# Regrouping the routed tokens of a transformer layer, and moving VectorE's last-batch steps ahead of the matmul units

## The chip, the core and the metric

The kernel runs on one NeuronCore of a Trainium2 chip. The core has five instruction streams that run side by side and meet at semaphores: TensorE (PE, matrix products), VectorE (DVE), ScalarE (ACT), GpSimd (POOL) and SyncE (SP, which here only issues transfers). The metric is the device time of one execution in microseconds (us), lower is better.

## What is computed

One layer on 8 batches of 512 tokens with 128 features: layer norm, causal attention with 16 heads of full 128-wide keys and queries, a projection and a residual; then layer norm, a router that gives every token its 2 best of 8 experts, the experts' gated feed-forward, a shared feed-forward for all tokens, and a residual.

```python
x = x + attention(layernorm(x))            # (8, 512, 128)
h = layernorm(x)
scores, indices = top_k(sigmoid(h @ router_w.T + bias), 2); scores /= sum(scores)
shared   = (silu(h @ Wg.T) * (h @ Wu.T)) @ Wd.T            # 256 inner features
combined = sum over e of w[t, e] * ((silu(h @ gate[e]) * (h @ up[e])) @ down[e])
x = x + shared + combined
```

## The kernel before

The program is one stream of **slots**. Slots 0 to 137 hold attention: a slot projects one (batch, head) unit, and scores an earlier one. From slot `FFN_AT` = 138 on a slot holds one feed-forward **unit**; below, slot u means the slot of unit u, counted from 0 at `FFN_AT`, so the last slots of attention have negative numbers. There are 69 units. A routed unit is two tiles of 128 rows of one expert, a shared unit is half of the inner features of one batch.

In slot u PE makes the gate and up products of unit u (`up(u)`) and then the down product of unit u-4 (`down(u-4)`), then whatever step of the last batch stands there (`after_attention`). ACT takes the silu of unit u, DVE multiplies it with the up product (L1611), ACT rounds that to half precision (L1335), DVE makes the remainder (L1614). `up(u)` waits for the multiply of unit u-3 (`DEEP` = 3), `down(u-4)` for the remainder of unit u-4. Each engine works off its slot's steps in the written order, so a step that waits holds what stands behind it on its engine.

Routed tokens are handled in three **parts** of whole batches (`SPLITS`). For each part DVE picks the experts of its tokens ("sort", 7 stages), PE counts them ("count", "rank"), DVE works out the slot of each token ("place"). Then POOL sends the rows of each tile of 128 tokens to their slots in `xs_dram` with two indirect transfers a tile (L953); SP reads the slots back transposed, four tiles (a quad, two units) at a time (L875), the first quad of a part only when all rows of the part's batches have landed; PE works through the part's units; ACT stores the results to `ys_dram` (L1339), one or two slots after the last down product; and POOL fetches them, again two indirect transfers a tile (L962), the first of a part only when all stores of the part have landed. DVE adds the two fetched rows, weighted, to the token (`combine`, `weigh_rows`, L1582), and SP stores the batch (L879). POOL's order is a plan: each send and fetch has a slot, and stands in that order in its queue.

Batch 7 ends attention last, so its steps lie among the feed-forward units: gather of its attention output (POOL), inverse of the sums ("rinv"), their spreading and the projection (PE), residual, statistics, three Newton steps and the norm (DVE), turning ("late", PE), the two half-precision copies ("late_copy"), router logits, exp (ACT), and then the last part's sort, count, rank, place and sends. `LAST_STEPS` and `LAST_PART_STEPS` give the slots.

Before the change the parts are batches 0 to 2, 3 to 5 and 6 to 7: 19, 19 and 15 units, then 16 shared units. Part 1's sort, count and rank stand in slots -11 to -3 and its 24 sends in slots 0 to 15; the last part's sort stands in slots 12 and 13, its rank and place in slot 15, its 16 sends from slot 16 on.

Of the kernel before, what the change touches and what calls it, by code (L numbers as in the profile page):

```python
# [14 lines left out]
P = 128  # L15
B, N, D = 8, 512, 128
# [17 lines left out]
GU_BOUND = 32.0 / W_BOUND ** 2  # L34
SPLITS = ((0, 12), (12, 24), (24, 32))
PARTS = len(SPLITS)
# [650 lines left out]
def body(nc, m, ctx):  # L687
# [90 lines left out]
    ys_stored = [sem(f"ys_stored{k}") for k in range(X_RING)]  # L778
    fetched = [sem(f"fetched{b}") for b in range(B)]

    zero_fills = [(g, first, min(ZERO_TILES, n - first)) for g, n in enumerate(SLOT_TILES) for first in range(0, n, ZERO_TILES)]
# [7 lines left out]
    with nc.Block() as block:  # L789

        @block.sync
        def _(sp):
# [83 lines left out]
            for b in range(B):  # L876
                sp.wait_ge(out_ready, (b + 1) * TB)
                sp.wait_ge(y_taken, taken_after(b))
                sp.dma_start(m.out[b, :, :].rearrange("(t p) d -> p t d", p=P), m.x_sb[:, seg(b, TB), :]).then_inc(out_stored, 16)  # L879
            sp.wait_ge(out_stored, 16 * B)  # L880

        @block.gpsimd
        def _(pool):
# [11 lines left out]
            for t in range(SLOTS):  # L895
# [51 lines left out]
                for g, i, k in sends_at(t):  # L947
                    if (i, k) == (SPLITS[g][0], 0):
                        pool.wait_ge(place_ready, g + 1)
                        pool.wait_ge(zero_filled, 16 * len(zero_fills))  # L950
                    if k == 0 and t > FFN_AT:
                        pool.wait_ge(gate_up, min(t - FFN_AT, UNITS_F))
                    nc.gpsimd.indirect_dma_start(out=m.xs_dram[g], out_offset=bass.IndirectOffsetOnAxis(ap=place[:, k, i:i + 1], axis=0),  # L953
                                                 in_=rows[:, i // TB % HN_RING, i % TB, :], in_offset=None).then_inc(rows_sent[i // TB], 16)
                for g, i, k in fetches_at(t):
                    if (i, k) == (SPLITS[g][0], 0):
                        for r in range(X_RING):
                            pool.wait_ge(ys_stored[r], 16 * stores_before(g, r))
# [3 lines left out]
                    nc.gpsimd.indirect_dma_start(out=yg(i)[:, k, :], out_offset=None, in_=m.ys_dram[g],  # L962
                                                 in_offset=bass.IndirectOffsetOnAxis(ap=place[:, k, i:i + 1], axis=0)).then_inc(fetched[i // TB], 16)
            for t in range(SLOTS, LAST_FETCH + 1):
                for g, i, k in fetches_at(t):
                    nc.gpsimd.indirect_dma_start(out=yg(i)[:, k, :], out_offset=None, in_=m.ys_dram[g],
                                                 in_offset=bass.IndirectOffsetOnAxis(ap=place[:, k, i:i + 1], axis=0)).then_inc(fetched[i // TB], 16)

# [383 lines left out]
        def _(dve):  # L1352
# [161 lines left out]

            def send_rows(t):
                c = sort
                for g, k in sorts_at(t):
                    t0, t1 = SPLITS[g]
# [7 lines left out]
                    else:  # L1526
# [9 lines left out]
                        else:  # L1536
# [3 lines left out]
                            else:  # L1540
                                nc.vector.tensor_tensor(picked[:, t0:t1, :], sel[:, 0, 0:T, :], s_, ALU.add).then_inc(picked_ready, 1)
                if (g := part_at("weigh", t)) is not None:
                    at = slice(*SPLITS[g])
# [41 lines left out]
            def combine(i):  # L1585
                b, r = divmod(i, TB)
                if r == 0:
                    dve.wait_ge(fetched[b], 16 * 2 * TB)
                    if not combined_first(b):
                        dve.wait_ge(y_taken, taken_after(b))  # L1590
                weigh_rows(i, 0)
                if r >= 1:
                    dve.wait_ge(half_added, i)
                    weigh_rows(i - 1, 1)
                if r == TB - 1:
                    dve.wait_ge(half_added, i + 1)
                    weigh_rows(i, 1)
# [25 lines left out]
            for t in range(SLOTS):  # L1623
# [4 lines left out]
                if group_at(t, PV_AT) is None:  # L1628
                    reduce_maxima(t)
                scale_weights(t)  # L1630
                feed_forward(t - FFN_AT)
# [44 lines left out]
```

## Time and profile before

| | |
|---|---|
| time, median of 3 runs | 702.94 us (700.42 to 703.34) |
| the profiled execution | 699.35 us, of which the span of instructions is 697.6 us |
| PE busy | 639.0 us, 92% of the span |
| DVE busy | 541.2 us, 78% |
| ACT busy | 459.9 us, 66% |
| POOL busy | 305.1 us, 44% |
| TensorE clock granted, mean | 0.979 of full |
| chain that ended last | PE 62%, DVE 16%, POOL 7% |

The busy shares are means over the two stages. Attention takes the first 527.6 us of the span, the feed-forward units the rest. In the digits of the profile, one for each fortieth of the span (17.4 us), PE is at 9 for most of attention, at 7 in the two slices from 541 to 575 us, and at 9 again up to the last slice; POOL is at 6 to 7 from 575 us up to the last slice.

### The profile page before, as it was taken

The page shows a single profiled execution, that of the slowest core. Times are in us where ns is not written, and L with a number is a line of the kernel's source. Part 1 is how long each engine was busy: PE and PEld are TensorE (multiplying, and loading weights), DVE is VectorE, ACT ScalarE, POOL GpSimd, SP SyncE. Part 2 cuts the span into 40 slices and gives each one's busy share as a digit, 9 for nine tenths or more (in the row PEclk, how much of TensorE's full clock was granted, in tenths as well). Part 3 has the DMA queues.
Part 4 walks back from the last instruction along what each step waited for, and adds up shares of the span by engine and source line. Part 5 has one row for each costly group of instructions (what it writes and reads, how often), then busy time and mean ns, then how long its engine had stood idle before and what let it go on. Part 6 is the DMA issues. An engine that isn't in the chain of part 4 may idle for free.

```text
span 697.6 us, 16418 instructions
## 1 busy us (share of the span) xinstructions
PE 639.0 (92%) x5432; PEld 394.5 (57%) x5432; DVE 541.2 (78%) x1903; ACT 459.9 (66%) x816; POOL 305.1 (44%) x512
## 2 busy tenths in 40 slices
PE   7478899999998999999899999999999779999992
PEld 7255455455554455555444555545556659999662
DVE  6799877778778878878887887786845767678895
ACT  3376677666766776776576777666768466777760
POOL 4393532223223312322247742231246536776773
PEclk9799999999999999999999999999999989999996
DMA  9200434432112211111123221102235538997424
GB/s 250 73 2 1 133 111 138 141 116 68 41 35 62 47 50 55 54 50 56 39 58 112 78 59 40 33 17 47 66 77 132 122 82 161 181 194 150 122 64 134
DMA packets 102768, 60.24 MB, mean 86 GB/s; under 512 B 44568, under 2 KB 94640, under 8 KB 102688
## 3 DMA queue, kind: packets, MB, share of 16 engines
q1 hardware_dynamic: 66144, 28.22, 17.0%
q10 hardware_dynamic: 32336, 22.29, 10.8%
q0 software_dynamic: 4208, 8.69, 5.4%
q8 instruction: 47, 0.77, 0.5%
q14 instruction: 33, 0.27, 0.1%
HBM read 19.62 MB, written 30.77 MB: 72 GB/s over the span
## 4 chain that ended last, share of the span: by engine, by line
PE 62%; DVE 16%; POOL 7%; issue 5%; ACT 4%; DMA 0%; ACTq 0%; POOLq 0%; DVEq 0%
PE bank L1019 9%; PE bank L1056 7%; PE bank L1040 7%; PE bank L1042 7%; PE bank L1041 7%; POOL p_sb L962 5%; DVE junk L1427 5%; PE bank L982 4%; PE bank L984 4%; PE bank L983 3%; DVE ql L1399 3%; PE bank L1136 3%; PE bank L1137 3%; PE bank L1138 3%; ACT qh L1264 2%
## 5 line engine op out<-in xcount | busy, mean ns | idle before, releaser
L1299 ACT ACTIVATE p_sb<-bank,inv_scale 128x512 f32<-128x512 f32 (+1 forms) x384 | 222.2, 614 | 40.7 <-PE bank L1042 33.8
L1427 DVE CUSTOM_DVE_ANT_0 junk<-bank,causal 128x512 bf16<-128x512 f32 (+3 forms) x512 | 221.7, 483 | 29.3 <-PE bank L1019 28.6
L914 POOL TENSOR_SCALAR_AFFINE_SELECT p_sb<-p_sb 128x384 f32<-128x384 f32 x128 | 67.0, 524 | 303.4 <-ACT p_sb L1299 303.3
L1041 PE MATMUL bank<-ql,ah 128*128 128x512 f16 (+3 forms) x512 | 153.2, 299 | 0.0
L1042 PE MATMUL bank<-qh,al 128*128 128x512 f16 (+3 forms) x512 | 152.7, 299 | 0.0
L1019 PE MATMUL bank<-ah,qh 128*128 128x512 f16 (+3 forms) x512 | 131.8, 301 | 20.7 <-DVE low L1427 19.2
L1040 PE MATMUL bank<-qh,ah 128*128 128x512 f16 (+3 forms) x512 | 146.9, 300 | 0.8 <-ACT p_sb L1299 0.8
L1399 DVE TENSOR_TENSOR ql<-bank,qh 128x512 f16<-128x512 f32 x128 | 88.5, 691 | 63.6 <-ACT qh L1264 62.1
L1264 ACT ACTIVATE qh<-bank 128x512 f16<-128x512 f32 x128 | 76.4, 597 | 60.9 <-PE bank L984 59.4
L1019 PEld LDWEIGHTS bank<-ah,qh 128*128 128x128 f16 x512 | 49.9, 97 | 77.7 <-DVE low L1427 46.4
L953 POOL DMA_INDIRECT xs_dram<-rows,place x64 | 65.4, 1021 | 33.5 <-issue 16.2
L1330 ACT ACTIVATE ah<-bank,inv_gate 128x512 f32<-128x512 f32 x69 | 47.5, 689 | 47.5 <-PE bank L1138 44.2
L1611 DVE SCALAR_TENSOR_TENSOR al<-bank,gu_scale,ah 128x512 f32<-128x512 f32 x69 | 51.6, 747 | 33.1 <-ACT ah L1330 31.6
L962 POOL DMA_INDIRECT p_sb<-ys_dram,place x64 | 65.2, 1018 | 23.4 <-issue 19.2
L1056 PE MATMUL bank<-p_sb,v_sb 128*9 128x512 f32 (+3 forms) x1024 | 74.9, 433 | 0.3 <-POOL p_sb L916 0.3
L1040 PEld LDWEIGHTS bank<-qh,ah 128*128 128x128 f16 x512 | 50.1, 98 | 40.5 <-issue 7.8
L1042 PEld LDWEIGHTS bank<-qh,al 128*128 128x128 f16 x512 | 50.1, 98 | 24.9
L1041 PEld LDWEIGHTS bank<-ql,ah 128*128 128x128 f16 x512 | 50.1, 98 | 21.5
L1136 PE MATMUL bank<-mh,wh 128*128 128x256 f16 x212 | 58.6, 277 | 0.2 <-issue 0.2
L1137 PE MATMUL bank<-ml,wh 128*128 128x256 f16 x212 | 58.7, 277 | 0.0
L1138 PE MATMUL bank<-mh,wl 128*128 128x256 f16 x212 | 58.6, 276 | 0.0
L982 PE MATMUL bank<-ah,mh 128*128 128x512 f16 x128 | 48.9, 382 | 8.4 <-PEq L234 6.9
(247 smaller groups left out, 1120.4 us busy)
## 6 DMA issues: line engine op xcount, KB each, us to landing
o_dram<-oT ACTq DMA_DIRECT2D x32, 256.0 KB, 2.0
ys_dram<-ql ACTq DMA_DIRECT2D x25, 256.0 KB, 3.7
xs_dram<-causal ACTq DMA_DIRECT2D x6, 832.0 KB, 4.8
wst<-in_Wkqv SPq DMA_DIRECT2D x8, 264.0 KB, 4.8
x_sb<-in_x SPq DMA_DIRECT2D x8, 256.0 KB, 5.8
out<-x_sb SPq DMA_DIRECT2D x8, 256.0 KB, 2.4
o_all<-o_dram SPq DMA_DIRECT2D x7, 256.0 KB
r_all<-r_dram SPq DMA_DIRECT2D x7, 256.0 KB
```

Source lines behind the costliest of these rows:

```text
L962: nc.gpsimd.indirect_dma_start(out=yg(i)[:, k, :], out_offset=None, in_=m.ys_dram[g], in_offset=bass.IndirectOffsetOnAxis(ap=place[:, k, i ...
L1019: last = nc.tensor.matmul(m.psum[M_BANK[n % 2]][:, at:at + w], qh[:, u % RING, i * P:(i + 1) * P], m.ah[:, seg(b, N, w)], start=True, stop ...
L1040: nc.tensor.matmul(bank, m.ah[:, keys], qh[:, s, c * P:N], start=True, stop=False)
L1041: nc.tensor.matmul(bank, m.ah[:, keys], ql[:, s, c * P:N], start=False, stop=False)
L1042: last = nc.tensor.matmul(bank, m.al[:, keys], qh[:, s, c * P:N], start=False, stop=True)
L1056: last = nc.tensor.matmul(m.psum[O_BANK][32 * j:32 * j + V1, c * P:N], m.v_sb[:, v // H * TB + c, v % H, :], p_sb[v % P_RING][:, P_AT[c]:P ...
L1136: nc.tensor.matmul(out, hi, x_h, start=True, stop=False)
L1137: nc.tensor.matmul(out, hi, x_l, start=False, stop=False)
L1264: nc.scalar.activation(qh[:, t % RING, :], m.psum[Q_BANK][:, :], ACT.Copy).then_inc(qh_ready, 1)
L1299: nc.scalar.activation(p_sb[v % P_RING][:, S_AT[k]:S_AT[k] + S_WIDTH[k]], m.psum[S_BANK[k]][:, 0:S_WIDTH[k]], ACT.Exp, scale=m.inv_scale[: ...
L1399: nc.vector.tensor_tensor(ql[:, t % RING, :], m.psum[Q_BANK][:, :], qh[:, t % RING, :], ALU.subtract).then_inc(ql_ready, 1)
L1427: last = nc.vector.tensor_tensor_reduce(out=junk[:, (3 * u + k) % 2, at:at + w], in0=m.psum[M_BANK[(3 * u + k) % 2]][:, at:at + w], in1=m. ...
```

## The change

The parts become batches 0 to 1, 2 to 4 and 5 to 7: 15, 19 and 19 units. The shared units of batches 0 and 1 (4 units) stand between part 1 and part 2; the other 12 shared units stand last. Part 2 therefore begins with unit 38, as before, and ends with unit 56 in place of 52. Part 1's sort to place stand in slots -27 to -19 and its sends in slots -18 to -7.

The steps of the last batch and of the last part move to later slots (sort in slot 14, count in 17, rank and place in 18, sends from slot 20 on, the router logits of batch 6 in slot 10 in place of 3). In seven of these slots (6, 7, 8, 11, 13, 17, 18) DVE does the last-batch step ahead of the unit's multiply and remainder in place of behind them; in slot 14 it does the first four sort stages ahead of them. The statistics, Newton steps and norm of batch 7 stand all in slot 8.

POOL's fetches wait no longer for `gate_up` but only for the stores, and the sends of the last part wait only for `place_ready`. The last tile's fetches have a semaphore of their own, so that the other tiles of batch 7 can be combined before these land, and batch 7 is stored in two pieces.

```diff
-SPLITS = ((0, 12), (12, 24), (24, 32))
+SPLITS = ((0, 8), (8, 20), (20, 32))
-LATE_LOGITS = 16
+LATE_LOGITS = 23
-LAST_STEPS = {"gather": 1, "rinv": 2, "spread": 3, "mult": NEVER, "proj": 4, "stats": 4, "aggr": 4, "newton0": 5, "newton1": 5, "newton2": 5, "norm": 5, "late": 6, "late_copy": 7, "logits": 8, "exp": 9, "split": 10}
+LAST_STEPS = {"gather": -1, "rinv": 3, "spread": 4, "mult": NEVER, "proj": 5, "stats": 5, "aggr": 5, "newton0": 5, "newton1": 5, "newton2": 5, "norm": 5, "late": 8, "late_copy": 8, "logits": 10, "exp": 11, "split": 12}
-LAST_PART_STEPS = {"sort": 9, "weigh": 10, "count": 11, "rank": 12, "place": 12, "expert": 13, "send": 13}
-SORT_LATE = ((0, 0, 0, 1, 2, 3, 4), (0, 0, 0, 0, 1, 1, 1))
+LAST_PART_STEPS = {"sort": 11, "count": 14, "rank": 15, "place": 15, "expert": 16, "send": 17, "weigh": 18}
+SORT_LATE = ((0, 0, 0, 1, 2, 3, 4), (0, 0, 0, 0, 0, 0, 0))
+SORT_FIRST = 4
-ORDER = ("part", 0), ("part", 1), ("part", 2), ("shared", 8)
-SHARED_ORDER = (6, 5, 0, 7, 1, 2, 3, 4)
+ORDER = ("part", 0), ("part", 1), ("shared", 2), ("part", 2), ("shared", 6)
+SHARED_ORDER = (0, 1, 6, 5, 7, 2, 3, 4)
...
-                    if k == 0 and t > FFN_AT:
+                    if t == FFN_AT:
+                        pool.wait_ge(pv_done, GROUPS)
+                    elif k == 0 and t > FFN_AT and g < PARTS - 1:
                         pool.wait_ge(gate_up, min(t - FFN_AT, UNITS_F))
...
-                    if k == 0 and t - FFN_AT <= UNITS_F:
-                        pool.wait_ge(gate_up, t - FFN_AT)
...
             def combine(i):
                 b, r = divmod(i, TB)
                 if r == 0:
-                    dve.wait_ge(fetched[b], 16 * 2 * TB)
+                    dve.wait_ge(fetched[b], 16 * 2 * (TB if b < B - 1 else TB - 1))
...
+                if i == TILES - 1:
                     dve.wait_ge(half_added, i)
                     weigh_rows(i - 1, 1)
+                    dve.wait_ge(last_fetched, 32)
+                    weigh_rows(i, 0)
...
+                chain_first = t in [step_at(name, B - 1) for name in ("rinv", "spread", "proj", "late_copy", "logits")] + [part_step_at(name, PARTS - 1) for name in ("count", "rank")]
+                if chain_first:
+                    take_products(t)
+                    after_attention(t)
+                if t == part_step_at("sort", PARTS - 1):
+                    sort_rows(sorts_at(t)[:SORT_FIRST])
                 feed_forward(t - FFN_AT)
-                if t >= FFN_AT:
+                if t >= FFN_AT and not chain_first:
                     take_products(t)
-                after_attention(t)
+                if not chain_first:
+                    after_attention(t)
                 send_rows(t)
```

POOL's queue from the last masks of attention to its end, before the change (`sums` and `o_all` are the gather of batch 7, `xs_dram` a send, `p_sb` a fetch; a row's last number counts equal instructions):

```order
L914 AFFINE_SELECT p_sb<-p_sb 128x3x128
L916 AFFINE_SELECT p_sb<-p_sb 128x128
L953 DMA xs_dram<-rows,place 4864x256 x6
L930 DMA sums<-o_dram 128x1x64
L931 DMA o_all<-o_dram 128x1x512
L953 DMA xs_dram<-rows,place 4864x256 x18
L953 DMA xs_dram<-rows,place 3840x256 x16
L962 DMA p_sb<-ys_dram,place 128x128 x64
```

The same of the change:

```order
L918 AFFINE_SELECT p_sb<-p_sb 128x3x128
L920 AFFINE_SELECT p_sb<-p_sb 128x128
L934 DMA sums<-o_dram 128x1x64
L935 DMA o_all<-o_dram 128x1x512
L959 DMA xs_dram<-rows,place 4864x256 x24
L966 DMA p_sb<-ys_dram,place 128x128 x60
L970 DMA p_sb<-ys_dram,place 128x128 x4
```

The 24 sends of part 1 have left this stretch, and the last part has 24 sends in place of 16, ahead of all 64 fetches.

DVE from the residual of batch 7 (`x_sb`) on, before the change (L1611 and L1614 are a unit's multiply and remainder):

```order
L1366 TENSOR_TENSOR x_sb<-bank,x_sb 128x512
L1495 BN_STATS bn<-x_sb 128x6 x4
L1499 BN_AGGR stats<-bn 128x2 x4
L108 TENSOR_SCALAR var<-stats 128x4
L109 TENSOR_SCALAR tmp<-var 128x4
L110 TENSOR_SCALAR rstd<-tmp 128x4
L111 TENSOR_TENSOR var<-var,rstd 128x4
L1611 SCALAR_TENSOR_TENSOR al<-bank,gu_scale,ah 128x512
L1614 TENSOR_TENSOR qh<-al,qh 128x512
L116 SCALAR_TENSOR_TENSOR tmp<-rstd,var 128x4
```

The same place of the change (L1628 and L1631 are now the unit's multiply and remainder, and none stands here):

```order
L1370 TENSOR_TENSOR x_sb<-bank,x_sb 128x512
L1499 BN_STATS bn<-x_sb 128x6 x4
L1503 BN_AGGR stats<-bn 128x2 x4
L108 TENSOR_SCALAR var<-stats 128x4
L109 TENSOR_SCALAR tmp<-var 128x4
L110 TENSOR_SCALAR rstd<-tmp 128x4
L111 TENSOR_TENSOR var<-var,rstd 128x4
L116 SCALAR_TENSOR_TENSOR tmp<-rstd,var 128x4
L118 SCALAR_TENSOR_TENSOR var<-tmp,var 128x4
L119 SCALAR_TENSOR_TENSOR rstd<-tmp,rstd 128x4
```

The chain now runs through to the norm in one piece, ahead of the multiply of unit 8 and the remainder of unit 7; before, those of one unit stood inside it and those of the next behind it.

DVE at the last part's rank, before the change (`ranks` is the copy of PE's counts, `above` begins the slot arithmetic that ends in `place`):

```order
L1611 SCALAR_TENSOR_TENSOR al<-bank,gu_scale,ah 128x512
L1614 TENSOR_TENSOR qh<-al,qh 128x512
L1383 COPY ranks<-bank 128x136
L1553 TENSOR_TENSOR above<-ranks,full_tiles 128x48
L1555 TENSOR_REDUCE n_tiles<-above 128x8
```

The same of the change:

```order
L1387 COPY ranks<-bank 128x136
L1628 SCALAR_TENSOR_TENSOR al<-bank,gu_scale,ah 128x512
L1631 TENSOR_TENSOR qh<-al,qh 128x512
L1564 TENSOR_TENSOR above<-ranks,full_tiles 128x48
L1566 TENSOR_REDUCE n_tiles<-above 128x8
```

The copy now stands ahead of unit 18's multiply, and the slot arithmetic still behind it.

## Rows read from the trace of the kernel before

**Rows 1.** Chain that ended last, stretch 578 to 698 us, by line.

```profile
by line: POOL p_sb L962 31.9%; issue 11.0%; PE bank L1136 10.7%; PE bank L1138 10.6%; PE bank L1137 10.6%; PE bank L1176 5.3%; PE bank L1174 5.2%; PE bank L1175 5.2%; DMA p_sb<-ys_dram,place 2.6%; DVE x_sb L1582 1.6%; POOLq L789 1.0%; DVEq 
```

**Rows 2.** Timeline, POOL: start us, us, engine, line, what, count, [idle before, releaser].

```profile
578.45 0.96 POOL L953 DMA_INDIRECT xs_dram<-rows,place  x1 [11.57 <-DVE place L1572]
...
598.95 1.12 POOL L953 DMA_INDIRECT xs_dram<-rows,place  x1 [0.30 <-issue]
...
635.61 0.97 POOL L962 DMA_INDIRECT p_sb<-ys_dram,place  x1 [4.18 <-PE bank L1138]
...
687.67 0.94 POOL L962 DMA_INDIRECT p_sb<-ys_dram,place  x1 [0.30 <-issue]
```

**Rows 3.** Timeline, DVE and SP at the end of the span.

```profile
690.78 2.19 DVE L1582 SCALAR_TENSOR_TENSOR x_sb<-p_sb,weight,x_sb 128x128 f32<-128x128 f32 x8 [0.95 <-DMA p_sb<-ys_dram,place]
...
693.00 0.37 SPq L879 DMA_DIRECT2D out<-x_sb  x1
```

**Rows 4.** Waits of PE, 527 to 615 us: for whom, total us, times, longest.

```profile
PE bank L1085 <- DVE hn L1512: 3.3, 1, 3.3
PE bank L1104 <- DVE picked L1541: 3.3, 1, 3.3
PE bank L1174 <- ACT ql L1325: 1.4, 2, 0.9
```

**Rows 5.** Stretches: us, PE, PEld, DVE, ACT, POOL busy (count), PE clock, DMA, GB/s.

```profile
323.20:386.40 63.20, 58.44 (x461) 31.13 (x460) 52.64 (x212) 43.43 (x78) 29.88 (x52) 1.00 0.21 60
386.40:445.90 59.50, 58.09 (x457) 30.84 (x456) 46.06 (x180) 42.67 (x77) 26.61 (x48) 1.00 0.19 58
...
504.00:527.60 23.60, 22.34 (x198) 12.74 (x197) 12.82 (x57) 17.46 (x32) 11.69 (x25) 1.00 0.35 90
```

**Rows 6.** Timeline, DVE: the norm of batch 7 and the last part's place.

```profile
547.24 0.68 DVE L1366 TENSOR_TENSOR x_sb<-bank,x_sb 128x512 f32<-128x512 f32 x1
...
552.74 1.21 DVE L1512 TENSOR_SCALAR hn<-x_sb,stats,rstd 128x128 f32<-128x128 f32 x4
...
578.00 0.17 DVE L1572 CAST place<-slot 128x16 int32<-128x16 f32 x1
```

**Rows 7.** Timeline, PE: projection of batch 7; first matmul of units 15, 16, 19, 38, 52.

```profile
545.72 1.11 PE L1074 MATMUL bank<-wp,onT 128*128 128x128 f32 x8
...
570.88 0.39 PE L1136 MATMUL bank<-mh,wh 128*128 128x256 f16 x1
...
575.29 0.40 PE L1136 MATMUL bank<-mh,wh 128*128 128x256 f16 x1
...
581.80 0.27 PE L1136 MATMUL bank<-mh,wh 128*128 128x256 f16 x1
...
619.78 0.27 PE L1136 MATMUL bank<-mh,wh 128*128 128x256 f16 x1
...
647.50 0.27 PE L1136 MATMUL bank<-mh,wh 128*128 128x256 f16 x1
```

**Rows 8.** Timeline, ACT: the router's exp between two table loads.

```profile
559.27 1.28 ACT L1258 ACT_TABLE_LOAD   x1
...
560.57 0.35 ACT L1258 ACTIVATE ex<-lg 128x32 f32<-128x32 f32 x2
```

**Rows 9.** Transfers by line: count, KB each, median us from issue to landing.

```profile
xs_dram<-rows,place POOLq DMA_INDIRECT x64, 2.3
...
ys_dram<-ql ACTq DMA_DIRECT2D x3, 128.0 KB, 2.9
...
xh<-x_dram SPq DMA_TRANSPOSE x7, 3.6
```

**Rows 10.** Timeline, ACT's queue: last store of part 1 and of part 2.

```profile
631.28 0.42 ACTq L1339 DMA_DIRECT2D ys_dram<-ql  x1
...
660.34 0.37 ACTq L1339 DMA_DIRECT2D ys_dram<-ql  x1
```

**Rows 11.** Stretches as in rows 5, after the last wait of rows 4.

```profile
570.00:580.00 10.00, 9.40 (x78) 7.62 (x79) 7.94 (x28) 3.66 (x7) 1.24 (x2) 0.68 0.32 73
```

More of the change, by code:

```diff
@@ L779, in body @@
     fetched = [sem(f"fetched{b}") for b in range(B)]
+    last_fetched = sem("last_fetched")
     zero_fills = [(g, first, min(ZERO_TILES, n - first)) for g, n in enumerate(SLOT_TILES) for first in range(0, n, ZERO_TILES)]
@@ L876, in _ @@
             for b in range(B):
[L877 to L880, printed above, removed]
+                tiles_by = (TB,) if b < B - 1 else (TB - 1, TB)
+                for first, end in zip((0,) + tiles_by, tiles_by):
+                    sp.wait_ge(out_ready, b * TB + end)
+                    sp.wait_ge(y_taken, taken_after(b))
+                    sp.dma_start(m.out[b, first * P:end * P, :].rearrange("(t p) d -> p t d", p=P), m.x_sb[:, b * TB + first:b * TB + end, :]).then_inc(out_stored, 16)
+            sp.wait_ge(out_stored, 16 * (B + 1))
         @block.gpsimd
@@ L959, in _ @@
                         pool.wait_ge(pv_done, GROUPS)
-                    if k == 0 and t - FFN_AT <= UNITS_F:
-                        pool.wait_ge(gate_up, t - FFN_AT)
                     nc.gpsimd.indirect_dma_start(out=yg(i)[:, k, :], out_offset=None, in_=m.ys_dram[g],
-                                                 in_offset=bass.IndirectOffsetOnAxis(ap=place[:, k, i:i + 1], axis=0)).then_inc(fetched[i // TB], 16)
+                                                 in_offset=bass.IndirectOffsetOnAxis(ap=place[:, k, i:i + 1], axis=0)).then_inc(fetched[i // TB] if i < TILES - 1 else last_fetched, 16)
             for t in range(SLOTS, LAST_FETCH + 1):
@@ L966, in _ @@
                     nc.gpsimd.indirect_dma_start(out=yg(i)[:, k, :], out_offset=None, in_=m.ys_dram[g],
-                                                 in_offset=bass.IndirectOffsetOnAxis(ap=place[:, k, i:i + 1], axis=0)).then_inc(fetched[i // TB], 16)
+                                                 in_offset=bass.IndirectOffsetOnAxis(ap=place[:, k, i:i + 1], axis=0)).then_inc(fetched[i // TB] if i < TILES - 1 else last_fetched, 16)
         @block.tensor
@@ L1513, in after_attention, with sort_rows @@
                     last.then_inc(hn_ready, 1)
-            def send_rows(t):
+            def sort_rows(steps):
                 c = sort
-                for g, k in sorts_at(t):
+                for g, k in steps:
                     t0, t1 = SPLITS[g]
@@ L1541, in send_rows @@
                                 nc.vector.tensor_tensor(picked[:, t0:t1, :], sel[:, 0, 0:T, :], s_, ALU.add).then_inc(picked_ready, 1)
+            def send_rows(t):
+                c = sort
+                if t == part_step_at("sort", PARTS - 1):
+                    sort_rows(sorts_at(t)[SORT_FIRST:])
+                else:
+                    sort_rows(sorts_at(t))
                 if (g := part_at("weigh", t)) is not None:
@@ L1587, in combine @@
                 if r == 0:
-                    dve.wait_ge(fetched[b], 16 * 2 * TB)
+                    dve.wait_ge(fetched[b], 16 * 2 * (TB if b < B - 1 else TB - 1))
                     if not combined_first(b):
                         dve.wait_ge(y_taken, taken_after(b))
-                weigh_rows(i, 0)
-                if r >= 1:
+                if i == TILES - 1:
                     dve.wait_ge(half_added, i)
                     weigh_rows(i - 1, 1)
+                    dve.wait_ge(last_fetched, 32)
+                    weigh_rows(i, 0)
+                else:
+                    weigh_rows(i, 0)
+                    if r >= 1:
+                        dve.wait_ge(half_added, i)
+                        weigh_rows(i - 1, 1)
                 if r == TB - 1:
@@ L1630, in _ @@
                 scale_weights(t)
+                chain_first = t in [step_at(name, B - 1) for name in ("rinv", "spread", "proj", "late_copy", "logits")] + [part_step_at(name, PARTS - 1) for name in ("count", "rank")]
+                if chain_first:
+                    take_products(t)
+                    after_attention(t)
+                if t == part_step_at("sort", PARTS - 1):
+                    sort_rows(sorts_at(t)[:SORT_FIRST])
                 feed_forward(t - FFN_AT)
-                if t >= FFN_AT:
+                if t >= FFN_AT and not chain_first:
                     take_products(t)
-                after_attention(t)
+                if not chain_first:
+                    after_attention(t)
                 send_rows(t)
```

## The prediction

> **What bounds the kernel now.** I read the chain of waits first, then POOL's timeline, then the waits of PE. From 578 us on the fetches are the largest entry of the chain, 31.9% and most of the 11.0% "issue" between them [rows 1]. POOL's timeline shows why [rows 2]: it stands idle 11.57 us until DVE has written the last part's `place`, sends from 578.45 us on, 16 transfers, then fetches part 0, waits 4.18 us for part 1's last store, and from 635.61 to 687.67 us issues 40 fetches with no hole. The row names PE as releaser, but PE's unit for that slot had long ended; the store issued at 631.28 us [rows 10] is what came last. After the last fetch comes a fixed tail [rows 2, 3]: data at 690.78, eight additions to 692.97, the store at 693.00, end at 697.6. So the end is first send + 119.15 us. PE is not the bound at the end; what it lost is 8 us of waits between 527 and 615 us [rows 4] and a lower clock behind the last of them [rows 11].
>
> The change can therefore gain only if it brings `place` forward, or shortens what follows it. I follow four things: when the first send comes (S), the sends, part 2's units, the last fetches. Times are those of the old trace, shifted where I say so.
>
> **Attention.** Part 1's sort to place moves from the tail of attention, where DVE is busy for 12.82 of 23.60 us, into full slots [rows 5]. There such a part has a price that shows: the stretch with part 0's sort takes 63.20 us, the next with as many slots 59.50, with DVE at 52.64 against 46.06 busy. That is 3.7 us. Part 0 shrinks from 12 to 8 tiles, which saves little, since most of its instructions are short; I take 0.7. So the feed-forward stage starts 3.0 us later. Bounds: from 1.3 us earlier (all of PE's 23.60 - 22.34 idle in the tail given back, nothing paid) to 4 us later. The 16 more sends in attention cost nothing on PE, since 24 sends stand in the 59.50 us stretch already.
>
> **From projection to place.** Let T be the end of PE's projection of batch 7, before 545.72 + 1.11 = 546.83 [rows 7]. It moves one slot (1.98 us, from unit 19 to 38 [rows 7]: 37.98 less 0.35 of register loads over 19 units) down, but loses the logits of batch 6 (0.3) and a wait in front of the spread: T = 547.7, so 0.9 later. The walk from T, with the old durations:
> - DVE residual to norm: 553.95 - 547.24 = 6.7 us with one unit's 1.35 inside [rows 6]; now 5.4 in one piece. Unit 8's multiply (0.75) follows at T+6.15. But `up(11)` waits for it, and PE has only slots 9 and 10 and the logits of batch 6 (4.2 us) until then: a new wait of 1.95 us.
> - The turning stands in slot 11 behind `up(11)`, and its bank is free only when DVE, in slot 10, has taken batch 6's logits: T+9.85, 1.7 us more of PE idle. Two half-precision copies to 11.85; units 12 and 13; logits at 14.95, taken at 15.25.
> - exp: the table load runs while ACT waits, the exp ends at 16.75 [rows 8]. DVE sorts four stages for 12 tiles (2.7), unit 14's multiply and unit 13's remainder (1.4), three stages (1.65): picked at 22.55.
> - PE's downs 10 and 12 wait 1.1 us each for ACT's copies behind the two table loads, as they do now [rows 4]. Count at 25.4, rank at 27.85. DVE copies it (0.3), does unit 18 (1.4, since the place arithmetic still stands behind it), then 2.75 us of arithmetic: place at T+32.35, first send at T+32.65 = 580.35.
>
> So the wait of 3.3 us for the norm and that of 3.3 us for the sort [rows 4] are gone, and in their place are 3.65 us before the turning; PE ends slot 18 at 575.55 in place of 581.80 [rows 7], 6 us earlier, but the sends come 1.9 us later than at 578.45, since three more slots stand ahead of them. With the 3.0 us of attention **S = 583.35**. Bounds: without any PE stall the rank ends at T+21.9 and S is 574.4; with a clock drop in one of the gaps, 582.4; plus attention.
>
> On the exp the trace shows 1.28 us of table load and the exp 0.02 us behind it [rows 8]. The Trainium skill (ScalarE: Activation LUTs, What ACT_TABLE_LOAD costs) adds a drain of about 1.38 us to each switch, 2.66 in all, which speaks against steps that wait for a switch. By it the exp, the place and the end would be 1.4 us later each and the time 719.4; as far as the row shows it has no chance, and the sum goes by the row.
>
> **Sends.** 24 in place of 16 at (598.95 - 578.45)/15 = 1.367 us [rows 2]: the last is issued at S+31.4 (29.0 at 1.26, the pitch without hiccups). All must land before part 2's first quad is read: 2.6 us (2.3 is the median [rows 9]), then two transposes, nearest row 3.6 us to landing [rows 9], taken 3.8 with the second one. Unit 38 can start at S+37.8 = 621.15. In the old kernel this wait was covered: the rows were there at 601, unit 38 came at 619.78. PE itself would be there at T+27.85+19 x 1.98+0.35+3.0 = 616.5, so PE now idles 4.6 us, and what hides the extra eight sends is gone. Such a wait has dropped the clock before: behind the 3.3 us at 570 the granted clock is 0.68 [rows 11], which is 1.2 GHz for part of the stretch, and from unit 15 to 16 it took 4.41 us [rows 7] in place of some 2.4 (1.98 and the rank). I add 2.0.
>
> **Part 2 and the last fetches.** Unit 56 starts 18 x 1.98 = 35.6 us after unit 38. Its store is issued 12.84 us after it (660.34 - 647.50 [rows 7, 10]), and the first fetch comes 3.4 us later, between the 2.9 us of landing [rows 9] and 635.61 - 631.28 = 4.33 [rows 2, 10]. By then POOL has long done parts 0 and 1 (S+86 = 669.4 against 675.0). 24 fetches, 16 before: 23 x 1.27 = 29.2 us, near the 0.94 + 0.30 of the last row, since PE and ACT are ending; 30.7 at the mean of 635.61 to 687.67. Tail: 3.1 to the data, two additions of the last tile 0.65 in place of 2.19 (the split store brings this), 4.6 to the end: 8.35.
>
> **Sum.** 583.35 + 37.8 + 2.0 + 35.6 + 16.25 + 29.2 + 8.35 = 712.55, against 697.6: 15 us more. The profiled execution would take 699.35 + 15 = 714.3. The median of the runs shown lies 3.6 us above it, so I give 702.94 + 15 = **718**. Not waiting for `gate_up` gains nothing: POOL was behind PE in all fetches but the first of part 1, and that one waited for a store.
>
> **Rivals.**
> (a) The sends are no wait. If they keep 1.26 us and the place comes by 579, unit 38 starts when PE gets there: 616.5 + 35.6 + 16.25 + 29.2 + 8.35 = 705.9, time 711. For it: PE's own path is only 4.6 us shorter. Against: hiccups of 0.2 to 0.5 us are in every stretch of sends.
> (b) Not slower. DVE's early steps take away every PE wait from slot 6 to 18, and attention pays nothing: S = 574.4, sends at 1.26, unit 38 at 574.4 + 29.0 + 5.9 = 609.3, the clock stays: 609.3 + 35.6 + 15.7 + 28.8 + 8.3 = 697.7, time 703. It decides from S at about 574: below it the kernel is faster by a us for each us. For it: the old waits named DVE. Against: the program order of PE puts ten slots between projection and rank, 19.8 us, so S cannot be much under 574.
> (c) Worse: the clock falls in the new waits of slots 11 to 16 too, the sends meet the transposes of part 1 and take 1.45 us. S = 585.5, unit 38 at 625.3; with the fetches at 1.335 the span is 718.4, the time 724.
>
> **How the numbers follow.** Forecast 0.62, (a) 0.15, (b) 0.15, (c) 0.08. The range takes in (a) and (c) and part of the way to (b): 707 to 724. A measurement of this kernel tells some 0.5%, 3.5 us, from no change. Slower by more: forecast, (a) and (c), 0.85; (b) is split, 0.08 the same and 0.07 faster.
>
> **What would show it.** In the profile after: the first send of the last part at 580 to 586 us with an idle time of POOL ahead of it of 50 us or so; a wait of PE of 3 to 6 us just ahead of unit 38, with a lower clock behind it; the first of the last 24 fetches idle until a store of part 2, not POOL's own queue; the stretch of part 1's sort in attention 3 to 4 us longer than its neighbours; waits of PE on DVE's multiply ahead of unit 11. The prediction is wrong if the first send stands before 575 us, or if PE does not wait at unit 38.

## The result, and the profile after

The changed kernel takes 723.03 us (median of 9 runs, 722.05 to 727.51); the kernel before, beside it, 701.87 us (10 runs, 699.50 to 703.49). The ratio is 1.0313, with a 95% interval of 1.0292 to 1.0334: slower by 21 us, where 15 were forecast. The profiled execution took 723.02 us, of which the span is 721.0; the span forecast was 712.55.

The rows that answer [rows 2], POOL's timeline of the changed kernel (start us, us, engine, line, what, count, idle before and releaser), with the last store of the last part on ACT's queue, as in [rows 10]:

```profile
588.21 1.06 POOL L959 DMA_INDIRECT xs_dram<-rows,place  x1 [45.89 <-DVE place L1583]
...
618.88 1.09 POOL L959 DMA_INDIRECT xs_dram<-rows,place  x1 [0.30 <-issue]
...
677.07 0.37 ACTq L1343 DMA_DIRECT2D ys_dram<-ql  x1
...
679.73 0.95 POOL L966 DMA_INDIRECT p_sb<-ys_dram,place  x1 [7.18 <-DMA ys_dram<-ql]
...
711.08 0.94 POOL L970 DMA_INDIRECT p_sb<-ys_dram,place  x1 [0.30 <-issue]
```

The last part's first send comes 9.8 us later than in [rows 2] and there are 24 of them, so the last leaves at 618.88 in place of 598.95. POOL then fetches parts 0 and 1 and stands idle until the last part's store has landed; 24 fetches follow; the last part had 16 before.

The waits of PE from its timeline, as in [rows 4]: first the one for POOL's mask in the last slot of attention, then, behind the row of ACT that explains it, the one at `down(6)`, then the one ahead of unit 38:

```profile
524.64 1.69 PE L1060 MATMUL bank<-p_sb,v_sb 128*9 128x512 f32 x16 [1.21 <-POOL p_sb L920]
...
559.20 0.63 ACT L1339 ACTIVATE qh<-al 128x512 f16<-128x512 f32 x1 [4.06 <-DVE al L1628]
560.56 0.28 PE L1178 MATMUL bank<-wh,qh 128*128 x1 [4.17 <-ACT ql L1329]
...
621.41 0.22 PE L1180 MATMUL bank<-wl,qh 128*128 x1
626.93 0.39 PE L1140 MATMUL bank<-mh,wh 128*128 128x256 f16 x1 [5.30 <-DMA ml<-xs_dram]
```

The last two rows are the wait that the prediction named: PE is through with unit 37's slot at 621.63 and waits 5.30 us for the rows of unit 38. The waits for the norm and for the sort [rows 4] are gone. In their place `down(6)` waits 4.17 us for ACT's copy of an earlier result, which stands behind ACT's rounding of unit 8, which waits 4.06 us for DVE's multiply, which stands behind the norm.

Stretches of the changed kernel, columns as in [rows 5] (the last three are TensorE's granted clock, the DMA share and GB/s); they answer [rows 11]:

```profile
555.00:570.00 15.00, 10.46 (x102) 8.83 (x100) 10.10 (x30) 5.84 (x11) 0.00 (x0) 0.77 0.29 71
...
590.00:620.00 30.00, 30.00 (x346) 26.02 (x344) 22.61 (x39) 22.33 (x39) 23.26 (x23) 1.00 0.58 141
...
626.00:632.00 6.00, 5.07 (x39) 3.99 (x40) 1.35 (x2) 1.80 (x4) 4.47 (x6) 0.72 0.89 157
```

The clock is 0.77 around the wait of 4.17 us and 0.72 behind that of 5.30 us, between its levels of 1.2 and 2.4 GHz, and full between the two.

### The profile page after: what moved, and what is told of

Same layout as the page of the kernel before. It is cut to its first block and busy times, and to the rows that moved or that the text cites. A ratio compares the mean times of both kernels' runs of the same rounds, so it can differ in the third digit from the quotient of the medians.

```text
span 721.0 us, 16416 instructions
## 1 busy us (share of the span) xinstructions
PE 640.4 (89%) x5432; PEld 394.5 (55%) x5432; DVE 540.7 (75%) x1903; ACT 459.9 (64%) x816; POOL 303.9 (42%) x512
## 5 line engine op out<-in xcount | busy, mean ns | idle before, releaser
L959 POOL DMA_INDIRECT xs_dram<-rows,place x64 | 64.0, 999 | 62.4 <-DVE place L1583 45.9
L1628 DVE SCALAR_TENSOR_TENSOR al<-bank,gu_scale,ah 128x512 f32<-128x512 f32 x69 | 51.6, 748 | 32.9 <-ACT ah L1334 30.9
L966 POOL DMA_INDIRECT p_sb<-ys_dram,place x60 | 61.9, 1032 | 25.2 <-issue 18.0
L1178 PE MATMUL bank<-wh,qh 128*128 (+1 forms) x276 | 50.5, 222 | 7.7 <-ACT ql L1329 6.0
```

## The experiments

The theory was that the regrouping alone costs the time, through the chain from the last part's `place` over 24 sends, the transposes, 19 units and the last store to 24 fetches; that DVE's early steps cost or bring little; and that the two edits at the end bring 1.5 us. Single profiles of programs that agree up to there begin the feed-forward units up to 2.5 us apart, counted from slot 0 of attention, so times of one trace are compared with that margin, and the verdicts come from the ratios. Part of the margin is the granted clock inside attention: from 338 to 346 us it is 0.79 in the traces of the end of the change alone and of the sort ahead of one unit (both below), and 1.00 in that of the kernel before, which does the same work there.

**The regrouping alone.** The kernel before with the three new tables:

```diff
-SPLITS = ((0, 12), (12, 24), (24, 32))
+SPLITS = ((0, 8), (8, 20), (20, 32))
-ORDER = ("part", 0), ("part", 1), ("part", 2), ("shared", 8)
+ORDER = ("part", 0), ("part", 1), ("shared", 2), ("part", 2), ("shared", 6)
-SHARED_ORDER = (6, 5, 0, 7, 1, 2, 3, 4)
+SHARED_ORDER = (0, 1, 6, 5, 7, 2, 3, 4)
```

> The kernel before with only the parts regrouped (2, 3 and 3 batches, two shared batches ahead of the last part); all steps in the slots of before, the units first, one store of the last batch. Theory (the regrouping alone is the loss: eight more sends ahead of part 2 and eight more fetches behind its last store): attention as long as in the changed kernel, so T = 546.8 + 5.3 = 552.1; first send about 33 us later, 585; PE reaches unit 38 at 619.8 + 5.3 = 625 with no wait; unit 56 at 660.7, its store at 673.5, first fetch at 676.2, last at 707.5, a tail of 10 to 11; span 718, 20 us over before: 718 to 725 us, within 5 us of the changed kernel. Rival (the loss comes from the steps that DVE does ahead of the units): 702 to 710 us.

Measured: 722.32 us, ratio 1.0285 (1.0257 to 1.0313). POOL's timeline:

```profile
589.98 1.05 POOL L953 DMA_INDIRECT xs_dram<-rows,place  x1 [43.70 <-PE bank L1138]
...
682.06 0.94 POOL L962 DMA_INDIRECT p_sb<-ys_dram,place  x1 [7.67 <-PE bank L1138]
...
712.08 0.94 POOL L966 DMA_INDIRECT p_sb<-ys_dram,place  x1 [0.30 <-issue]
```

The regrouping alone gives the changed kernel's time, with the units first in every slot. The first send came 5 us later than expected, and no wait stood ahead of unit 38, as expected; that unit's first row:

```profile
629.92 0.27 PE L1136 MATMUL bank<-mh,wh 128*128 128x256 f16 x1
```

So the path to unit 38 is another one here. PE comes to it 3 us later than in the changed kernel, and the rows would have been there no sooner than about 629.8 us (an estimate: the second transpose is issued at 625.89, and in the changed kernel unit 38 starts 3.9 us behind it). This run shows what the regrouping costs in all; what the sends and the fetches cost is shown by the runs without them, in the changed kernel.

**Everything but the regrouping.** The same three tables put back in the changed kernel.

> The changed kernel with the parts of before (3, 3 and 2 batches, all shared units last); DVE's early steps, the later slots, the freed fetches and the split last store stay. Theory (the regrouping is the loss): attention back at 527.6, T = 547.7, first send at T + 34 to 35 = 582, 16 sends to 602.5, unit 38 reached at 616 with no wait for its rows, and POOL then the bound from its first send on: 80 transfers at 1.29 us, last at 685, end at 694 to 697; time 696 to 703 us, 0 to 6 us faster than before. Rival (the early steps and the later slots are the loss): 712 to 720 us. Rival (they are a mixed loss): between 704 and 711 us.

Measured: 702.68 us, ratio 1.0003 (0.9987 to 1.0020). The loss is gone whole, and nothing is gained. The rows of its POOL:

```profile
583.80 0.96 POOL L959 DMA_INDIRECT xs_dram<-rows,place  x1 [16.02 <-DVE place L1583]
...
689.38 0.94 POOL L966 DMA_INDIRECT p_sb<-ys_dram,place  x1 [0.30 <-issue]
```

From the first send on POOL has no hole: 79 intervals of 1.336 us. Here its queue is the bound, and what the early steps and later slots did to PE does not matter while the first send comes at 583.80.

**Units first again.** In the changed kernel:

```diff
-                chain_first = t in [step_at(name, B - 1) for name in ("rinv", ...
+                chain_first = False
```

> The changed kernel with chain_first false: in the seven slots DVE does the unit's multiply and remainder first and the last batch's step behind them. Theory: PE's wait of 4.17 us at down(6), which stands behind ACT's copy, behind unit 8's multiply, behind the norm, is gone, and with it the lower clock of the slots behind; but the norm ends some 1.4 us later and the sort still waits in its slot. First send 585 to 588 in place of 588.2, and all behind it moves with it: 719 to 723 us. Rival (the early steps cost the time): first send under 580, 710 to 715 us. Rival (they pay): first send after 590, 725 us or more.

Measured: 723.04 us, ratio 1.0309 (1.0277 to 1.0342). First send 587.63, against 588.21. The wait at `down(6)` is gone; waits of 2.03 and 1.96 us at the turning and behind it stand there. So DVE's early steps in these slots are worth nothing that the runs can tell, in either direction: they trade one wait for another. (The sort's first four stages stay ahead of unit 14 here.)

**The end of the change alone.** The kernel before, with:

```diff
-                    if k == 0 and t - FFN_AT <= UNITS_F:
-                        pool.wait_ge(gate_up, t - FFN_AT)
...
-                                                 ...).then_inc(fetched[i // TB], 16)
+                                                 ...).then_inc(fetched[i // TB] if i < TILES - 1 else last_fetched, 16)
...
+                tiles_by = (TB,) if b < B - 1 else (TB - 1, TB)
```

> The kernel before with only the end of the change: fetches held by stores alone, the last tile's fetches on a semaphore of their own and the last batch stored in two pieces. Theory: the first fetch of part 1 still waits 4 us for a store, so dropping the wait for gate_up gives nothing; the last additions take 0.7 in place of 2.2 us, so the end comes 1.5 us earlier: ratio 0.996 to 0.999, if the last store lands as fast as before. Rival (the store of one tile lands later than that of four, as the tail of the changed kernel looks): ratio 1.000 to 1.002. Rival (gate_up did hold the fetches): 0.990 to 0.995.

Measured: 702.42 us, ratio 1.0005 (0.9986 to 1.0024): the 1.5 us did not come, and the number is that of a rival, but not for its reason. Its first fetch of part 1 waits 4.08 us for a store, so the wait on `gate_up` was indeed worth nothing. What took the other gain is the instruction DRAIN, with which each engine closes the block; the chain of waits gives POOL's only 1.0% (`POOLq L789` in [rows 1]) and puts it amid the fetches. The groups of the block's closing line, in the kernel before, the changed kernel and this one (engine, operation, count, shortest/median/longest ns, first and last start us):

```profile
L789 POOLq DRAIN  x1: 17176/17176/17176, 680.2 to 680.2; - x1
```
```profile
L791 POOLq DRAIN  x1: 24621/24621/24621, 696.1 to 696.1; - x1
```
```profile
L790 POOLq DRAIN  x1: 24626/24626/24626, 677.1 to 677.1; - x1
```

They end at 680.2 + 17.2 = 697.3, 720.75 and 701.7 us, 0.2 us ahead of the end of each span, and the last fetch starts at 687.67 [rows 2], 711.08 and 692.03. In 13 of the 14 traces of this study the drain of POOL ends 9.67 to 9.68 us after the start of its last transfer (10.00 in the other), whatever the additions and stores do. In the changed kernel the last store is issued at 714.37 and lands 1.5 us later: 5 us under that cover. Before the change it landed 2 us under it.

**No shared batch ahead of the last part.** In the changed kernel:

```diff
-ORDER = ("part", 0), ("part", 1), ("shared", 2), ("part", 2), ("shared", 6)
+ORDER = ("part", 0), ("part", 1), ("part", 2), ("shared", 8)
```

> The changed kernel with no shared batch ahead of the last part (all eight stand last), so the part's first unit is unit 34 and PE reaches it 8 us sooner. Theory (the chain of place, 24 sends, transposes, 19 units, stores, 24 fetches sets the end; PE only waits on it): first send near 588 us, PE waits 12 to 14 us ahead of unit 34, which starts near 627 as unit 38 did; last fetch near 711; 720 to 726 us, no worse than the changed kernel by over 3. Rival (PE's work is the bound, so idle time of PE ahead of the part counts in full): 8 us more, 729 to 733 us.

Measured: 725.48 us, ratio 1.0325 (1.0295 to 1.0356). PE's wait ahead of the part's first unit, and the last fetches with one that took 3 us longer than the others:

```profile
627.72 0.39 PE L1140 MATMUL bank<-mh,wh 128*128 128x256 f16 x1 [11.08 <-DMA ml<-xs_dram]
```
```profile
706.16 3.97 POOL L966 DMA_INDIRECT p_sb<-ys_dram,place  x1 [0.30 <-issue]
...
714.17 0.94 POOL L970 DMA_INDIRECT p_sb<-ys_dram,place  x1 [0.30 <-issue]
```

Four units' work (8 us) was taken away ahead of the wait, and the part's first unit starts within a us of where it did (626.93), the first send 2 us later (590.13). PE's idle time there is not the bound; the sends are. The shared units ahead only fill it.

**Eight sends left out.** In the changed kernel; the wait for that batch's rows is left out too:

```diff
+                    if i // TB == 5:
+                        continue
                     nc.gpsimd.indirect_dma_start(out=m.xs_dram[g], ...
```

> The changed kernel without the 8 sends of batch 5, the first batch of the last part (their rows stay zero, so that batch's output is left out). Theory (unit 38 waits for the sends, by 5.3 us, and the clock behind it costs 2): last send at 607 in place of 618.9, PE reaches unit 38 at 621.6 with no wait, all behind it 5 to 8 us earlier; 714 to 718 us. Rival (the wait is hidden by something else that ends as late): 721 to 724 us. Rival (the sends count in full): 8 x 1.33 = 10.7 us, 711 to 713 us.

Measured: 717.08 us, ratio 1.0204 (1.0170 to 1.0237), 6 us under the changed kernel. No wait stands ahead of unit 38, and the last part's first fetch starts at 674.72 in place of 679.73, though this trace's first send came 2 us later (590.28). So the eight more sends cost the 5.3 us of the wait and the lower clock behind it, not their whole 10.7. By the ratios the gain is 7.7 us.

**Eight fetches left out.** In the changed kernel, at both places of the fetches; the wait for them is left out too:

```diff
+                    if i // TB == 5:
+                        continue
                     nc.gpsimd.indirect_dma_start(out=yg(i)[:, k, :], ...
```

> The changed kernel without the 8 fetches of batch 5, the first 8 of the last 24 (its tokens get another addend of the same size, so their output is left out; the additions stay). Theory (the last part's fetches stand behind its last store, one after the other on POOL's queue, and the end is 9.7 to 9.9 us behind the start of the last): first fetch of the part still at its store, near 680; last near 701; 9 to 10.5 us off the changed kernel, 711 to 715 us. Rival (units and additions end as late): 717 to 724 us.

Measured: 715.76 us, ratio 1.0201 (1.0167 to 1.0234), 7.3 us under the changed kernel (7.9 by the ratios), and 0.8 beyond the range of the theory. Its POOL:

```profile
681.01 0.94 POOL L968 DMA_INDIRECT p_sb<-ys_dram,place  x1 [7.17 <-DMA ys_dram<-ql]
...
697.71 3.96 POOL L974 DMA_INDIRECT p_sb<-ys_dram,place  x1 [0.30 <-issue]
...
704.47 0.94 POOL L974 DMA_INDIRECT p_sb<-ys_dram,place  x1 [0.30 <-issue]
```

From the first fetch to the last it is 23.46 us, 7.9 less than the 31.35 of the changed kernel, and would be 10.9 less without the one issue of 3.96 us. What makes a single issue three us longer, here and in the run with no shared batch ahead, was not found.

**Part 1's sends out of attention.** In the changed kernel, with the two shared batches between parts 0 and 1:

```diff
-        at = 6 * part_step_at("send", g)
+        at = 6 * (part_step_at("send", g) if g != 1 else FFN_AT)
```

> The changed kernel with part 1's 24 sends in the feed-forward slots 0 to 15 as in the kernel before, and the two shared batches between part 0 and part 1, so that the part 1 units come as late as before; its sort stays in attention. Theory (POOL's masks behind the sends hold PE's second attention product at the end of attention): the wait of 1.2 us on the mask is gone and the feed-forward begins 1.2 to 2 us earlier after slot 0 of attention than in the changed kernel (506.0 us from the first subtraction of slot 0 to the first multiply of unit 0; before 500.3); time 719 to 723 us. Rival (it is DVE's sort alone): 505.5 to 506.5 us as in the changed kernel.

Measured: 720.55 us, ratio 1.0268 (1.0238 to 1.0297). From slot 0 to unit 0 it is 502.6 us, 3.4 less than in the changed kernel; the theory had 1.2 to 2. The page's group of PE's second attention product in the changed kernel and here (busy us, mean ns, idle before it and whose) says the same:

```profile
L1060 PE MATMUL bank<-p_sb,v_sb 128*9 128x512 f32 (+3 forms) x1024 | 74.9, 433 | 3.4 <-POOL p_sb L920 3.4
```
```profile
L1060 PE MATMUL bank<-p_sb,v_sb 128*9 128x512 f32 (+3 forms) x1024 | 74.9, 433 | 0.3 <-POOL p_sb L920 0.3
```

POOL also masks attention's scores, and a mask that stands behind two sends comes late for PE. The remaining 502.6 - 500.3 = 2.3 us is the sort in slots 115 and 119, which take 6.89 and 6.03 us in place of 5.41 and 5.20.

**A large first part.** Since POOL's idle time before the change stands ahead of part 1's fetches [rows 2], a version was tried with more of part 0 to fetch first: the kernel before with the end of the change, two rings of buffers cut from 6 to 5, and

```diff
-SPLITS = ((0, 12), (12, 24), (24, 32))
+SPLITS = ((0, 16), (16, 24), (24, 32))
```

> The kernel before with the end of the change and parts of 4, 2 and 2 batches (two rings cut from 6 to 5 buffers to make room). The last part is as small as before, but 32 in place of 24 fetches are ready when POOL has done the last sends, so that it need not wait for part 1's stores. Theory (from the last part's place on POOL's queue sets the end): the idle time of 4.2 us ahead of part 1's first fetch is gone, 80 transfers in a row at 1.285 us from 578 to 581, last fetch at 680 to 684, end 9.7 to 9.9 us later if PE's last units allow it: 695 to 700 us, ratio 0.990 to 0.997. Rival (PE and the last additions are nearly as late): 1.000 to 1.003. Rival (the larger sort in attention costs as much): 1.003 to 1.01.

Measured: 706.42 us, ratio 1.0061 (1.0035 to 1.0087): slower. The wait did not go, it moved:

```profile
603.12 1.13 POOL L956 DMA_INDIRECT xs_dram<-rows,place  x1 [0.30 <-issue]
...
611.30 1.01 POOL L963 DMA_INDIRECT p_sb<-ys_dram,place  x1 [7.05 <-DMA ys_dram<-ql]
...
694.81 0.95 POOL L963 DMA_INDIRECT p_sb<-ys_dram,place  x1 [0.30 <-issue]
```

A larger part 0 has its last store later too, and now 64 fetches stand behind that wait in place of 40. The ratio lies in the range of the rival with the larger sort, too. The first send, at 583.24 against 583.47 with the end alone, does not show a delay by the sort, and the wait, 7.05 against 4.08 us, covers the 2.8 us by which the last fetch is later (694.81 against 692.03); but this is within the margin of single traces, so the sort's share stays open. What the two smaller rings cost was not measured apart.

**The sort ahead of one unit.** The kernel before with the end of the change, and DVE's first four sort stages in the gap that [rows 8] leaves it while ACT loads tables:

```diff
-SORT_LATE = ((0, 0, 0, 1, 2, 3, 4), (0, 0, 0, 0, 1, 1, 1))
+SORT_LATE = ((0, 0, 0, 1, 2, 3, 4), (0, 0, 0, 0, 0, 0, 0))
...
+                if t == part_step_at("sort", PARTS - 1):
+                    sort_rows(sorts_at(t)[:SORT_FIRST])
                 feed_forward(t - FFN_AT)
```

> The kernel before with the end of the change and one piece of its early steps: in slot 12 DVE does the first four sort stages ahead of unit 12's multiply (it stands idle there for 3.2 us behind ACT's two table loads), the other three behind it in the same slot. Theory: picked is ready some 4 us earlier, PE's wait of 3.3 us ahead of the count goes, place, first send and part 1's last store come 3 us earlier, and so do the 40 fetches behind that store: ratio 0.993 to 0.997. Rival (the delayed multiply brings the wait back at a down product, and the clock with it, as in the changed kernel): 0.998 to 1.003.

Measured: 702.42 us, ratio 1.0006 (0.9987 to 1.0025). The wait for the sort went and the first send came at 579.24, 4.2 us earlier than the 583.47 of the run with the end alone, and the end did not move:

```profile
639.22 0.98 POOL L964 DMA_INDIRECT p_sb<-ys_dram,place  x1 [6.94 <-DMA ys_dram<-ql]
...
691.28 0.94 POOL L964 DMA_INDIRECT p_sb<-ys_dram,place  x1 [0.30 <-issue]
```

POOL only waits longer for part 1's last store (6.94 us, 4.08 with the end alone). In the old grouping that store, and so PE's way through units 0 to 37, sets the end; the first send does not. And PE's way had not become shorter, since the wait for the norm, 3.24 us, still stood, with a clock of 0.77 from 552 to 567 us.

**One slot later, with and without the sort ahead.** So both waits were to be shortened. The turning and all steps behind it were put one slot later, so that PE does one more unit ahead of the norm:

```diff
-..., "late": 6, "late_copy": 7, "logits": 8, "exp": 9, "split": 10}
+..., "late": 7, "late_copy": 8, "logits": 9, "exp": 10, "split": 11}
-LAST_PART_STEPS = {"sort": 9, "weigh": 10, "count": 11, "rank": 12, "place": 12, "expert": 13, "send": 13}
+LAST_PART_STEPS = {"sort": 10, "weigh": 11, "count": 12, "rank": 13, "place": 13, "expert": 14, "send": 14}
```

With the sort ahead:

> As the run with the sort ahead in slot 12, but the turning and all steps behind it one slot later. Theory: the turning still comes when the norm is ready, with a wait of 1.3 in place of 3.3 us, and PE has done one unit more by then; the sends come no later, part 1's last store 2 us earlier again: ratio 0.990 to 0.995. Rival (the sends, one slot later, become the bound): as in the run without this shift, or slower by up to 2 us.

Without it:

> The kernel before with the end of the change and the turning and all steps behind it one slot later, but the sort as before (three stages in the next slot, all behind the units). Theory (what was gained with both edits is the lower clock of TensorE, which follows a wait of 3.2 us or more and so stays as long as one of the two waits, norm or sort, stands): the wait for the norm shrinks to 1.0 to 1.3 us, that for the sort stays 3.3 us with a granted clock near 0.77 behind it; part 1's last store some 2 us earlier at most: ratio 0.996 to 1.001. Rival (the shift alone pays, the sort does not matter): 0.989 to 0.994.

Measured with it: 695.74 us, ratio 0.9918 (0.9894 to 0.9942); without it 699.96 us, ratio 0.9959 (0.9938 to 0.9979). The stretches 552 to 567 and 567 to 582 us with it and then without it, columns as in [rows 5], and PE's two waits without it:

```profile
552.00:567.00 15.00, 12.23 (x151) 10.48 (x148) 13.33 (x37) 11.90 (x21) 9.12 (x10) 1.00 0.52 125
567.00:582.00 15.00, 13.04 (x155) 11.75 (x153) 13.26 (x41) 9.05 (x17) 3.50 (x4) 1.00 0.57 115
```
```profile
552.00:567.00 15.00, 12.24 (x149) 10.48 (x147) 11.56 (x30) 11.70 (x20) 9.35 (x10) 1.00 0.55 124
567.00:582.00 15.00, 9.86 (x91) 8.09 (x89) 10.64 (x38) 5.11 (x10) 0.00 (x0) 0.77 0.24 54
```
```profile
556.28 0.63 PE L1086 MATMUL bank<-ident,hn 128*128 128x128 f32 x4 [1.02 <-DVE hn L1513]
...
572.38 0.22 PE L1105 MATMUL bank<-ones,picked 128*64 128x128 f16 x1 [3.03 <-DVE picked L1542]
```

With the shift alone the clock stays full in the first stretch and falls in the second, around the wait for the sort; with both edits it is full in both. The sort ahead, worth nothing by itself (1.0006), brings the ratio from 0.9959 to 0.9918 once the wait for the norm is short too. (The two intervals overlap by 0.0004.) The 3.2 us that the theory for the shift alone named is not a bound: a wait of 3.03 us stands in the stretch of 0.77 here, and one of 3.30 us reaches into a stretch of 1.00 in the kernel before. Part 1's fetches then begin nearly without a wait:

```profile
631.73 0.95 POOL L964 DMA_INDIRECT p_sb<-ys_dram,place  x1 [1.30 <-DMA ys_dram<-ql]
...
683.51 0.95 POOL L964 DMA_INDIRECT p_sb<-ys_dram,place  x1 [0.30 <-issue]
```

The kernel with both edits is faster than the one before, by 0.8%, and than the changed one: it keeps the old parts and takes over from the change the sort stages ahead of a unit (and the end, which is worth nothing).

## Why the prediction was right, and where its terms were off

The forecast said slower, by 15 us, from the regrouping. That is shown: the regrouping alone gives 1.0285, everything else 1.0003. The runs that take one piece of it away give back 6 us (the sends), 7.3 (the fetches) and 2.5 (part 1's sends among the masks); with the 2.3 of the sort that is 18 of the 21 us, and 21 of 22 by the ratios. They were not taken away together. What it named in the profile came: a first send behind 45.9 us of idle time, a wait of PE of 5.30 us (4.6 forecast) ahead of unit 38 with a clock of 0.72 behind it, and the first of the last fetches held by a store. The first send, at 588.21, came after the 580 to 586 it gave. The time lies 5 us over the forecast, and that it is not 8.6 is luck: the forecast added 3.6 us because the profile before was a short run (699.35 us, median 702.94), and the profile after lies on its median (723.02, 723.03). Span against span it is 721.0 - 712.55 = 8.45 us, by its own terms:

- **Attention** +2.4, to the end of batch 7's projection (553.10 against 550.7). Unit 0 starts at 532.91 in place of 527.62, so 5.3 later, over the bound of 4. The step that failed is the sentence that 16 more sends in attention cost PE nothing: they cost 3.4 us of late masks by the run with late sends, 3.1 by PE's idle time for the masks. The sort itself cost 2.3, against 3.0. The row was misread, too: of part 0's 24 sends only ten start in the 59.50 us stretch (from 387.8 to 402.8 us), the others in the one before. POOL is busy for 26.61 us of that stretch [rows 5], so there is room between its masks; in the changed kernel it never stands idle for more than 0.31 us from 508.5 to 528.4 us.
- **From the projection to the first send** +2.45 (35.1 against 32.65). DVE's chain to the norm took 5.4 us as forecast. But the wait that it causes was put at `up(11)` with 1.95 us; it came at `down(6)` with 4.17, through ACT's order of work, and brought the lower clock. What stands behind DVE's multiply on ACT was not followed. The turning then came 2.8 us later after the projection than forecast (565.74 - 553.10 = 12.6 against 9.85), 1.6 of it because unit 11's slot ahead of it took 3.57 us, at the lower clock, in place of 1.98. The rest of the chain kept its length.
- **Sends to unit 38** +0.9: 38.7 against 37.8. Units to the last store -0.3, store to first fetch -0.74 (2.66 against 3.4).
- **Last fetches** +2.15: 31.35 against 29.2. The pitch was 1.25 us from 698.58 on, when PE had ended and DVE had only additions left, but up to 2.2 before.
- **Tail** +1.57: 9.92 against 8.35. Wrong in kind: the split store was given 1.5 us, but POOL's drain covers it. The 9.9 us between [rows 2] and the end of the span stood there to be read; the prediction filled them with the chain of additions and store that ends 2.3 us sooner.

**The sentence on what bounds the old kernel** was half wrong: "the end is first send + 119.15 us" held as a sum in that trace, but a first send 4.2 us earlier (the sort ahead of one unit) changed nothing. Of the two waits of POOL in [rows 2], the later one, for part 1's store, decided. For the changed kernel the rule was right, since there the sends hold unit 38 (eight sends less: 6 us less).

**The rivals.** (a), that the sends are no wait, fell with the wait of 5.30 us. (b) fell with the first send. Of (c) the clock came true, around `down(6)`, but the pitch of the sends was 1.333 us, not 1.45. In its numbers (c), to which 0.08 was given, came nearest, with unit 38 at 625.3 against 626.93 and a time of 724 against 723.03; but it got there in part by the slower pitch, which did not come, and without the late masks, which did. "Not waiting for `gate_up` gains nothing" held.

On the router's exp the row decides again: in the changed kernel the table load starts at 571.44 us, takes 1.28, and the exp starts at 572.74, 0.02 us behind it, as in [rows 8]. The Trainium skill (ScalarE: Activation LUTs, What ACT_TABLE_LOAD costs) adds some 1.4 us of drain to such a switch; no run here shows it.

## What to carry to other kernels

Where one queue issues scattered transfers one by one, count what stands behind the last event that it must wait for: making the last group larger adds its transfers on both sides of the compute, and neither order of steps tried here gave them back. Look for the wait that ends last among several on that queue, since removing an earlier one only lengthened it here, and shorten all the long idle gaps of TensorE in a stretch together, since the lower clock behind one that was left ate what the others gave. Before the end of a kernel is shortened, see which engine's closing instruction ends it.

## What the hardware showed

- POOL's closing drain ends 9.67 to 9.68 us after the start of its last indirect transfer in 13 of 14 traces, though that transfer's data is there 2.5 us after its start in the changed kernel. Whether another last instruction on POOL would shorten it was not tried.
- The lower clock does not follow a given wait each time. In the kernel before the stretch 552 to 567 us, with the wait of 3.30 us for the norm, has a clock of 1.00, and the next, with that for the sort, 0.77. With the end of the change alone it is 0.77 already in the first, and 0.89 in the second. In the run with both edits, with waits of 1.03, 1.25 and 1.96 us in these stretches, it is 1.00 throughout.
- One indirect transfer's issue took 3.96 and 3.97 us in place of 0.94, once in a trace each, with nothing on its engine to explain it; this is seen in 2 of the 14 traces.
